# Scan layer: other steps for GpSimd's products, and two silu activations side by side

### Which function is being tuned?

```python
hs, gate = split(x @ W_in.T)
hs = silu(conv1d(hs) + conv_b)                  # u
dt_r, Bm, Cm = split(hs @ W_x.T)
dt = softplus(dt_r @ W_dt.T + b_dt)
state = exp(dt * A) * state + dt * B * u         # along the positions
y = sum_n(state * C)
y = (y + hs * Dp) * silu(gate)
return y @ W_out.T
```

### What was edited?

The set of pooled steps keeps its eight members but three of them are others: 9, 11, 13 become 8, 10, 15. The silu of the gate is done in step 12 right behind the silu of `u`, where it was done in step 6 by itself.

```diff
-    POOLED = (2, 4, 6, 9, 11, 13, 17, 19)
+    POOLED = (2, 4, 6, 8, 10, 15, 17, 19)
...
-    SILU_GATE_AT, SILU_AT, LN_AT, READ_AT = 6, 12, 24, 3
+    SILU_AT, LN_AT, READ_AT = 12, 24, 3
...
-                    if k == SILU_GATE_AT:
+                    if k == SILU_AT:
+                        if not last:
+                            silu_u(c, 1 - p)
                         silu_gate(c, p)
                     if not last:
-                        if k == SILU_AT:
-                            silu_u(c, 1 - p)
                         if k == LN_AT:
```

### What did one profiled run look like?

The page is one execution under the profiler, slowest core; times in us unless marked ns, Lnnn a source line. Parts: engine busy times, 40 slices in busy tenths (PEclk is TensorE's granted clock), DMA queues, the critical chain, the costliest instruction groups (busy, mean ns, idle before and its releaser), DMA issues. The chain is left out here.

```text
span 9802.1 us, 147440 instructions
## 1 busy us (share of the span) xinstructions
PE 8629.3 (88%) x39146; PEld 5476.8 (56%) x39250; DVE 7672.2 (78%) x9029; ACT 5792.9 (59%) x10526; POOL 6775.1 (69%) x3316
## 2 busy tenths in 40 slices
PE   8999998978888888888888888888888888888778
PEld 2774676635555555555555555555555555555557
DVE  7005201249999999999999999999999999999976
ACT  1222122356776776777776777767777767777632
POOL 0000000149999899999899999999999999998920
PEclk9999999978888888888888888888988988888899
DMA  0000001433333333333333333333333333333342
GB/s 25 13 13 26 9 17 48 140 91 103 107 104 104 105 102 106 105 104 103 104 103 106 105 104 104 103 103 106 104 104 105 102 105 105 104 103 105 94 144 69
DMA packets 582826, 884.28 MB, mean 90 GB/s; under 512 B 57203, under 2 KB 242519, under 8 KB 580967
## 3 DMA queue, kind: packets, MB, share of 16 engines
q1 hardware_dynamic: 582039, 874.93, 28.8%
HBM read 778.24 MB, written 96.47 MB: 89 GB/s over the span
## 5 line engine op out<-in xcount | busy, mean ns | idle before, releaser
L1351 POOL TENSOR_TENSOR mm_hc<-mm_h,mm_c 128x1024 f32<-128x1024 f32 x2048 | 4810.5, 2361 | 615.4 <-DVE mm_h L1301 545.5
L1301 DVE TENSOR_TENSOR_SCAN mm_h<-mm_da,mm_carry,mm_p_x 128x512 f32<-128x512 f32 x3072 | 3758.9, 1266 | 0.0
L1052 PE MATMUL mm_p_y<-mm_ident,mm_hc 128*128 128x128 f32 x16384 | 2545.6, 306 | 138.7 <-POOL mm_hc L1351 92.9
L1052 PEld LDWEIGHTS mm_p_y<-mm_ident,mm_hc 128*128 128x128 f32 x16384 | 2086.7, 157 | 766.8 <-issue 574.5
L1283 DVE TENSOR_TENSOR mm_p_x<-mm_du,mm_p_b 128x512 f32<-128x512 f32 x3072 | 1951.0, 682 | 131.9 <-POOL mm_du L1335 67.3
L1185 ACT ACTIVATE mm_da<-mm_dt,mm_a 128x512 f32<-128x512 f32 x3072 | 2044.5, 715 | 12.5 <-POOL mm_dt L1332 2.6
L1294 DVE TENSOR_TENSOR_SCAN mm_h<-mm_p_x,mm_carry,mm_bu 128x512 f32<-128x512 f32 x1024 | 1253.7, 1266 | 328.1 <-ACT mm_p_x L1173 273.1
L1033 PE MATMUL mm_p_b<-mm_parts,mm_pick 48*128 48x512 bf16 x1536 | 676.5, 441 | 746.5 <-DVE mm_p_x L1283 746.5
L1342 POOL TENSOR_TENSOR mm_bu<-mm_du,mm_b 128x1024 f32<-128x1024 f32 x512 | 1208.8, 2361 | 0.0
L1033 PEld LDWEIGHTS mm_p_b<-mm_parts,mm_pick 48*128 48x128 bf16 x1536 | 144.9, 94 | 1766.6 <-DVE mm_p_x L1283 1256.6
L1191 ACT ACTIVATE mm_carry<-mm_h,mm_keep_now 128x2 f32<-128x2 f32 x2047 | 591.2, 289 | 872.0 <-DVE mm_h L1301 776.5
(11 more groups left out here) (233 smaller groups left out, 9715.4 us busy)
## 6 DMA issues: line engine op xcount, KB each, us to landing
mm_c<-bc SPq DMA_DIRECT2D x2048, 256.0 KB, 3.2
mm_b<-bc SPq DMA_DIRECT2D x512, 256.0 KB, 3.5
xn<-fc_xn SPq DMA_DIRECT2D x256, 128.0 KB, 2.1
mm_xn<-xn SPq DMA_DIRECT2D x64, 512.0 KB, 4.5
mix<-mm_out SPq DMA_DIRECT2D x128, 256.0 KB, 3.4
co_xo<-mix SPq DMA_DIRECT2D x128, 256.0 KB, 2.8
at_xT<-in_xT SPq DMA_DIRECT2D x4, 2048.0 KB, 10.6
at_xnow<-in_x SPq DMA_DIRECT2D x16, 512.0 KB, 4.5
```

Source lines behind the costliest of these rows:

```text
L1052: mm = nc.tensor.matmul(y_block(tb, j), hc[:, k % HB, j, tb * P:(tb + 1) * P], ident_sb[:, :], is_transpose=True, start=False, stop=(k % N ...
L1301: nc.vector.tensor_tensor_scan(h[:, k % 4, j, :], da[:, k % 4, j, :], p_x[:, j, :], carry[:, p, k, j:j + 1], ALU.mult, ALU.add).then_inc(s ...
L1351: nc.gpsimd.tensor_tensor(hc[:, k % HB, :, :], h[:, k % 4, :, :], c_sb[:, k % CRING:k % CRING + 1, :].broadcast_to([P, 2, T]), ALU.mult).t ...
```

### How long did it take before?

| | before |
|---|---|
| time, median of 3 | 9805.16 us (9802.16 to 9806.17) |
| profiled execution: time / span | 9803.86 / 9802.1 us |
| PE (TensorE) busy | 8629.3 us, 88% |
| DVE (VectorE) busy | 7672.2 us, 78% |
| POOL (GpSimd) busy | 6775.1 us, 69% |
| ACT (ScalarE) busy | 5792.9 us, 59% |

### What was predicted before the run?

The prediction took VectorE to set the pace in the scan layer, save for waits of pooled scans. Per chunk 4.3 us gone, about 2 and 0.2 to 0.6 us added, near 2.1 us saved, 135 us in all: 9670 us, range 9600 to 9735.

### Faster or slower?

| | before | after |
|---|---|---|
| time, median of 4 | 9803.79 us (9802.16 to 9806.17) | 9726.48 us (9716.41 to 9741.09) |
| profiled execution: time / span | 9803.86 / 9802.1 us | 9726.04 / 9724.2 us |
| ACT busy | 5792.9 us | 5636.7 us |

The account below looks back on a forecast made before the run.

Parts of the forecast that it names:

- The stop behind the silu of u goes: Pooled scans, mostly step 13: their waits for ScalarE's decay, 4.3 us per chunk, would be gone.
- GpSimd takes back about 2 us: Steps 8 and 10 would each wait about 1 us for GpSimd's products, about 2 us per chunk.
- 0.2 to 0.6 us survive at step 15: Behind a silu pair of about 6.4 us, step 15 would wait 0.2 to 0.6 us per chunk in the mean.
- the late bank: ScalarE enters the silu block late, emptying a bank TensorE fills later; step 15 waits 3.5 us, 9880 us; slower 0.06.
- The arithmetic of the sum: Per chunk: 4.3 us gone, about 2 and 0.2 to 0.6 us added, near 2.1 us saved; 135 us over 64.
- The table loads saved at step 6 are off the path: Step 6, the gate's silu's old place: the table loads saved there were claimed to be off the path; no size given.

### Why was the prediction right, and why the gain is smaller?

The main cause of the outcome: before the change VectorE stood still 3.85 us a chunk at step 13, a pooled step (one whose product GpSimd makes), while ScalarE loaded a table, ran the silu of u and loaded the table back before it wrote the decay of that step, which the scan needs. No pooled step stands there any more, and these 3.85 us are gone, 246 us of 64 chunks. Against that stand 1.48 us at step 15 (95 us), where ScalarE's longer silu block (two silus between two table loads) still ends too late, and 1.59 us for GpSimd's products at steps 8 and 10 (102 us), with 0.45 us gone at step 11. In sum the waits of the pooled scans fell by 78 us, the time by 77 us, to 9726.48 us. With the moved steps alone the kernel took 9697.59 us, with the joined silus alone 10021.53 us, against 9805.74 us before: the gain is the moved steps', and the joining without them costs 216 us.

Point by point:

- **The stop behind the silu of u goes (4.3 us per chunk).** Right: the waits for ScalarE of before are gone. The 0.45 us of step 11 stood mostly in the row of ScalarE but were GpSimd's: in those 33 waits the scan began 0.12 us after the product's end and 1.2 us after the decay's (medians).
- **GpSimd takes back about 2 us.** Right in kind, and near: steps 8 and 10 wait 0.64 and 0.95 us. In every second chunk step 8 waits only 0.35 us in the mean; those are the chunks that begin with a pause of VectorE of about 2.3 us, in which GpSimd can catch up.
- **0.2 to 0.6 us survive at step 15.** This is the term that failed: 1.48 us. I counted the block by its own instructions, as if ScalarE could begin it on time. It couldn't: ScalarE must first empty the last convolution bank, a stretch of PSUM that TensorE fills, and that came late. TensorE must now spread B for step 13 (copy its row to all partitions) ahead of that bank's last piece, and for that it waits for VectorE's product of step 11. With TensorE at full clock this leaves 0.55 us of wait at step 15 (28 of 62 chunks). In the other 34 chunks the clock granted to TensorE was down on the way to that bank, to 0.50 to 0.66 in the mean, and step 15 waited 2.01 to 3.34 us; about 61 of the 95 us go with the lower clock, for which the forecast had no term. With the gate's silu put ahead of the emptying of that bank the wait at step 15 fell to 0.01 us and the time to 9637.71 us. I had named the late bank, as the way to the slower side, with 3.5 us of wait; it came, at less than half of that in the mean, and near it in only four chunks (3.33 us). A mechanism one can name and bound belongs in the sum with a middle value.
- **The arithmetic of the sum.** 4.3 less 2 less 0.4 is 1.9 us, not the 2.1 I carried on; that is 13 us. Measured are 1.2 us per chunk. The forecast of 9670 us lay 56 us low; 64 times (1.48 - 0.4) is 69 us, less 26 us for GpSimd's smaller 1.59, plus those 13, is 56. The time lies 9 us under the upper end of the range (9600 to 9735 us), and that is in part luck: had GpSimd taken the full 2 us, the same sum gives about 9752 us.
- **The table loads saved at step 6 are off the path.** Right in the old order: step 9 waited 0.03 us. In the new order it isn't: with the gate back in step 6 the decay of step 8 comes late, and step 8 waits 1.86 us. So the joining takes 1.22 us from step 8 and adds 0.60 us at step 10 and 1.08 us at step 15; as it was made it cost 0.46 us a chunk, 29 us.
- **GpSimd's waits and the wait at step 15 hang together.** With half of GpSimd's product left out in steps 8 and 10 the kernel took 9561.12 us: both waits vanished, TensorE's granted clock stayed at 1.00 on the way to the last bank in all 62 chunks, and the wait at step 15 fell to 0.58 us. I had added up GpSimd's waits and step 15's as if they were separate.

The Trainium skill ("ScalarE: Activation LUTs", Table sets: the hidden batching unit) advises to batch activations by table set. Here the joining of the two silus alone saved ScalarE 157 us of busy time (5792.9 to 5636.3) and made the kernel 2.2% slower: the longer block stood right before a pooled step, whose wait grew from 3.85 to 5.69 us. The place of the block decided.

### What carries over to other kernels?

When one engine must do a long block at a fixed place, move the steps that need it away from the end of the block, and then look at what has to happen before the block may begin: here putting work that was ready ahead of the wait was worth 89 us, more than the change itself. A row of waits can name the wrong engine, as at step 11; look at which of the two really ended last. When a step is moved, list every engine's instructions that move with it in program order, since work that was skipped at the old place (here a spread of B) appears at a new one. Small waits can cost twice, when TensorE's clock falls behind them and something waits for TensorE next. Saved table loads count only where others wait for the engine that saves them.

### What did the runs show of the hardware?

TensorE did the same four matmuls in 1.88 us at a granted clock of 1.00 and in 3.62 us at 0.50. After a wait of about 2.5 us the clock was down in 28 of 32 chunks, after one of 1.0 to 2.1 us in 6 of 30, and with half of the product left out, after waits of at most 1.6 us, in none of 62. So the work behind a wait of TensorE took up to nearly twice as long, where the clock was down; what decides whether it falls the runs don't show.

A switch of ScalarE's table cost the load alone, 1.28 us: the load at 5039.29 starts 0.02 us after the activation before it ends, and the silu follows at 5040.58. The Trainium skill ("ScalarE: Activation LUTs", What ACT_TABLE_LOAD costs) gives 1283 ns for the load, which agrees, and 2.66 us in all with a drain; the drain doesn't show here.

Between the turns of the loop over pairs of chunks VectorE stood idle for 1.8 to 2.7 us with no releaser in the trace, 30 times in the layer, 69.9 us in all, and 64.6 us before the change:

```profile
5108.79 1.29 DVE L1283 TENSOR_TENSOR mm_p_x<-mm_du,mm_p_b 128x512 f32<-128x512 f32 x2 [2.08 <-issue]
```

It lies where the loop jumps back. The Trainium skill ("Runtime: NRT & Kernel Launch", Instruction fetch mechanics) says that a taken branch out of the loaded pages stalls the engine until the target is fetched; the place fits, but no run here tried it. GpSimd can catch up in this pause, which fits the smaller waits at steps 4 to 8 in the chunk behind it (0.02, 0.06 and 0.35 us, against 0.56, 0.95 and 0.94 us in the others).
